# A four-stage gated block on one core: earlier V0, weights in four issues, rows spread by TensorE, folded norms and Wq, a last unit in halves

### What is the reference?

```python
# x, ctx: (8, 128, 128)
x = x + tanh(g_xattn[0]) * attention_16_heads(layernorm(x), ctx)   # q, k, v, o with biases
x = x + tanh(g_ffn[0]) * experts(layernorm(x))
x = x + tanh(g_xattn[1]) * attention_1_head(layernorm(x), ctx)     # q = x @ Wq + bq, k and v alike
x = x + tanh(g_ffn[1]) * tanh(layernorm(x) @ W @ A1 @ A2 + bias)

def experts(x2):
    weights, indices = gate(x2, Wg)             # sigmoid scores, 4 of 16, shares times 2.5
    for e in range(16):
        we = sum(weights * (indices == e), -1)
        h = silu(x2 @ W1[e].T + b1[e]) * (x2 @ W3[e].T + b3[e])
        y = y + (h @ W2[e].T + b2[e]) * we[:, None]
```

### What does the change do?

- The values (of both attentions) of the first two sequences are projected in the prologue; all values go through one bank, at steps 5, 10 and 13. The second term of the first keys is placed by DMAs that ACT issues.
- The expert weights are loaded by one issue at each of the steps 0, 11, 14 and 18, not by four in a row ahead of the steps.
- Three units, not two, are begun inside the attention steps. For units 0 and 1 a product with a broadcast column of the identity spreads the routing row, and ACT copies it out. The second norm of the second half of the sequences is made for three sequences and then for one.
- The keys of attention 2 are multiplied by a centred Wq, and the query bias product with the keys is kept beside them. x2 itself is turned, without being normalised, and the scores are scaled by each token's rstd and get the bias product in one DVE pass. In the last part, the three weights are multiplied by a centring matrix, x3 is turned as it is, and the rstd and the bias come in one DVE pass behind the product.
- The last unit is taken in two halves of its 512 columns.
- Filler products: five at step 9, four ahead of the expert loop, and two instead of four in the tail.

```diff
-STEPS_V = (1, 2, 7, 8)
-STEPS_K1 = (3, 5)
-STEPS_WF = (33, 34)
-STEP_REST = 6
+STEPS_V = (0, 5, 10, 13)
+STEPS_K1 = (4, 7)
+STEPS_W = (0, 11, 14, 18)
+STEPS_WF = (33, 34, 35)
+STEP_WQ = 14
+STEPS_M = (33, 35)
+STEP_REST = 9
...
-STARTED = 2
+STARTED = 3
...
-STEP_EXP = 43
+STEPS_SILU = (41, 44, 46)
+STEPS_WEB = (44, 45)
...
+BY_PE = 2
+LAST = 2 * E - 1
+LAST_PARTS = (slice(0, HT // 2), slice(HT // 2, HT))
...
+            if norm == 1 or (norm, k) == (2, 0):
+                return seqs_range(k)
+            return (range(HB, B - 1), range(B - 1, B))[k - 1] if norm == 2 else SETS[k]
...
+                    if term == part and (n, part) != (0, 1):
...
-            for s in range(WEB):
+            for s in range(BY_PE, WEB):
...
+            pool.tensor_scalar(centre[:, :], ident, -1.0 / D, None, ALU.add).then_inc(centred, 1)
...
-                if e == 1:
+                if e == 5:
                     add_bias(0, 1)
-                if e in (E - 4, E - 3):
-                    add_bias(1, e - (E - 4))
-            root(2, 0)
...
+                if e == E - 4:
+                    root(2, 0)
+            for h in range(HALVES):
+                add_bias(1, h)
+            for k in range(1, 3):
+                root(2, k)
...
+                    for r, term in enumerate(K_PARTS):
+                        if term == 1:
+                            act.dma_start(ks[r::ROWS, 0, :, :], parts[0][:, 1, :]).then_inc(rows_in[0], 16)
...
-            for n in range(2):
-                act.wait_ge(rows_in[n], 16 * len(Q_PARTS))
-            for c, (lo, hi) in enumerate(CHUNKS):
+
+            def load_weights(c):
+                lo, hi = CHUNKS[c]
                 act.dma_start(w_raw[:, lo:hi, :], w_big[:, lo:hi, :]).then_inc(raw_in[c], 16)
...
+                if step in STEPS_W:
+                    load_weights(STEPS_W.index(step))
...
+                if step in STEPS_WEB:
+                    n = STEPS_WEB.index(step)
+                    act.wait_ge(web_mm, n + 1)
+                    act.activation(web[:, n, :], ps[:, web_bank(n), :], ACT.Copy).then_inc(web_evac, 1)
+                if step in STEPS_SILU:
+                    silu(STEPS_SILU.index(step))
...
-            def queries(k):
-                act.wait_ge(q1_mm, k + 1)
-                act.activation(q1_t[:, set_tok(k)], ps[:, stage_bank("queries", k), set_cols(k)], ACT.Identity,
-                               bias=wa[:, A_COL + 2:A_COL + 3]).then_inc(q1_evac, 1)
-
             def exponentials(k):
                 act.wait_ge(negm1_done, k + 1)
-                for i, b in enumerate(SETS[k]):
-                    e = act.activation(pr[:, b, :], ps[:, stage_bank("scores", k), tok(i)], ACT.Exp, scale=scale1,
-                                       bias=negm1[:, 1, b:b + 1], accum_out=den1[:, 0, b:b + 1])
+                for b in SETS[k]:
+                    e = act.activation(pr[:, b, :], pr[:, b, :], ACT.Exp,
+                                       bias=negm1[:, 0, b:b + 1], accum_out=den1[:, 0, b:b + 1])
                 e.then_inc(p_done, 1)
 
...
-                act.wait_ge(f_mm, k + 1)
-                act.activation(flat(fft[:, set_seqs(k), :]), ps[:, stage_bank("last", k), set_cols(k)],
-                               ACT.Tanh).then_inc(f_tanh, 1)
-
-            high_h(0)
+                act.wait_ge(f_scaled, k + 1)
+                act.activation(fft[:, set_seqs(k), :], fft[:, set_seqs(k), :], ACT.Tanh).then_inc(f_tanh, 1)
...
+            def spread_row(e):
+
+                pe_.wait_ge(wt_evac, 1)
+                pe_.wait_ge(turned_evac, B - 1)
+                pe_.matmul(ps[:, web_bank(e), :], ident[0:E, e:e + 1].broadcast_to([E, P]), wt_t[:, half(0)],
+                           start=True, stop=True).then_inc(web_mm, 1)
...
+            def fold_keys(n, bank):
+
+                wait(pe_, m_evac, n)
+                weights = wq_c[:, :] if n < 2 else wa[:, A_COL + 2:A_COL + 3].broadcast_to([P, P])
+                pe_.matmul(ps[:, bank, :], weights, k1_t[:, half(n % 2)], start=True, stop=True).then_inc(m_mm, 1)
...
+                if step == ST_LAG:
+                    pe_.wait_ge(v_evac, 2)
+                    keep_busy(5, V_BANK)
...
+                    pe_.matmul(ps[:, V_BANK, 0:D], wb[:, W_Q1:W_Q1 + D], centre[:, :], start=True,
+                               stop=True).then_inc(wf_mm, 1)
...
+                if step == STEPS_WF[2]:
+                    pe_.wait_ge(wf_evac, 3)
+                    pe_.matmul(ps[:, 1, 0:D], centre[:, :], wf[:, 1, :], start=True, stop=True).then_inc(wf_mm, 1)
+                if step in STEPS_M:
+                    fold_keys(STEPS_M.index(step), 0)
...
-                if step in (STEP_EXP, STEP_EXP + 2):
-                    if step == STEP_EXP:
-                        pe_.wait_ge(low_done, 1)
-                        pe_.wait_ge(wt_evac, 1)
-                        pe_.wait_ge(exp_done, NG)
-                    up((step - STEP_EXP) // 2)
+                if step == STEP_N2 + 8:
+                    pe_.wait_ge(gate_evac, 1)
+                    up(0, slice(0, 1))
+                if step == STEP_N2 + 9:
+                    up(0, slice(1, 2))
+                if step == STEP_N2 + 10:
+                    turn_weights(0)
+                if step == STEP_N2 + 11:
+                    up(1, slice(0, 1))
+                    for n in range(BY_PE):
+                        spread_row(n)
+                if step == STEP_N2 + 12:
+                    up(1, slice(1, 2))
+                if step == STEP_N2 + 13:
+                    pe_.wait_ge(web_evac, 1)
+                    up(2)
...
+                for part, toks in enumerate(LAST_PARTS if u == LAST else (slice(0, HT),)):
+                    pe_.wait_ge(hi_done, u + part + 1)
+                    pe_.matmul(y[:, toks], wh[:, e, cols], hh[:, w, toks], start=False, stop=False,
+                               skip_group_check=True)
+                    pe_.matmul(y[:, toks], wl[:, e, cols], hh[:, w, toks], start=False, stop=False,
+                               skip_group_check=True)
+                    pe_.wait_ge(lo_done, u + part + 1)
+                    pe_.matmul(y[:, toks], wh[:, e, cols], hl[:, w, toks], start=False, stop=True,
+                               skip_group_check=True).then_inc(w2_done, 1)
 
...
+            def turn_x2(k):
+                pe_.wait_ge(x2_done, k + 1)
+                turn_sequences(SETS[k], stage_bank("norm 3", k), 0, x2)
+
+            def turn_x3(k):
+                pe_.wait_ge(x3_done, k + 1)
+                turn_sequences(SETS[k], stage_bank("norm 4", k), 0, x3)
+
+            def scores(k):
                 pe_.wait_ge(xn_t_ready, norm_count(3, k))
-                pe_.matmul(ps[:, stage_bank("queries", k), set_cols(k)], wb[:, W_Q1:W_Q1 + D], xn_t[:, set_tok(k)],
-                           start=True, stop=True).then_inc(q1_mm, 1)
-
-            def scores(k):
-                pe_.wait_ge(q1_evac, k + 1)
                 for i, b in enumerate(SETS[k]):
-                    m = pe_.matmul(ps[:, stage_bank("scores", k), tok(i)], q1_t[:, tok(b)], k1_t[:, tok(b)],
+                    m = pe_.matmul(ps[:, stage_bank("scores", k), tok(i)], xn_t[:, tok(b)], m_r[:, 0, tok(b)],
...
-                bank = ps[:, stage_bank("last", k), :]
-                pe_.wait_ge(var_ready, norm_count(4, k))
-                pe_.matmul(bank[:, set_cols(k)].rearrange("p (b d) -> p b d", d=D), ones_row[:, :],
-                           row_sb[0:1, 3 * D:4 * D].unsqueeze(1).broadcast_to([1, len(SETS[k]), D]), start=True,
-                           stop=True)
                 pe_.wait_ge(xn_t_ready, norm_count(4, k))
                 for i, b in enumerate(SETS[k]):
-                    m = pe_.matmul(bank[:, tok(i)], xn_t[:, tok(b)], wf[:, 1, :], start=False, stop=True,
-                                   skip_group_check=True)
+                    m = pe_.matmul(ps[:, stage_bank("last", k), tok(i)], xn_t[:, tok(b)], wf[:, 2, :], start=True,
+                                   stop=True)
...
             pe_.wait_ge(b2_in, 16)
+            pe_.wait_ge(web_evac, BY_PE)
             open_sum(0)
+            keep_busy(4, 5)
+            pe_.wait_ge(x1_done, B)
             for u in range(STARTED, 2 * E):
                 if u == E:
                     pe_.wait_ge(low_done, 2)
...
                 if u >= DOWN_LAG:
                     down(u - DOWN_LAG)
                 if u == 3:
-                    pe_.wait_ge(x1_done, B)
                     norm_turn(2, 1)
+                    norm_turn(2, 2)
                 if u == 5:
                     gate_scores(1)
-                if u == 12:
+                if u == 13:
                     turn_weights(1)
-                if u == 14:
+                if u == E:
                     open_sum(1)
+                if u in (E, E + 2):
+                    pe_.wait_ge(wt_evac, 2)
+                    fold_keys(2 + (u - E) // 2, 6)
                 if u == E + 5:
```

(97 more changed lines are left out.)

310 lines of the change are left out of this document (163 added, 147 removed).

### Where does the old version spend its time?

The page is one execution under the profiler, slowest core; times in us unless marked ns, Lnnn a source line. Parts: engine busy times, 40 slices in busy tenths (PEclk is TensorE's granted clock), DMA queues, the critical chain, the costliest instruction groups (busy, mean ns, idle before and its releaser), DMA issues.

```text
span 183.1 us, 3213 instructions
## 1 busy us (share of the span) xinstructions
PE 155.6 (85%) x1046; PEld 101.9 (56%) x1046; DVE 128.2 (70%) x336; ACT 92.8 (51%) x183; POOL 87.1 (48%) x89
## 2 busy tenths in 40 slices
PE   7756991999999898674999969999999999689873
PEld 2222551544546554443888647688888878266541
DVE  6763592878888485188679697667788767497962
ACT  3254351677778561532648625556556464713421
POOL 8354178999972000252553655466566555032030
PEclk9999998599999957997899999999999999957997
DMA  3967999400000000733244231425334310000003
GB/s 128 314 178 200 275 354 309 80 6 3 6 2 6 0 4 7 188 98 116 61 108 109 62 137 54 157 94 130 128 119 112 125 60 4 0 0 0 0 0 115
DMA packets 12175, 17.61 MB, mean 96 GB/s; under 512 B 1744, under 2 KB 7008, under 8 KB 12160
## 3 DMA queue, kind: packets, MB, share of 16 engines
q1 hardware_dynamic: 11584, 14.27, 27.5%
q10 hardware_dynamic: 576, 3.15, 5.2%
HBM read 13.61 MB, written 0.59 MB: 78 GB/s over the span
## 4 chain that ended last, share of the span: by engine, by line
PE 54%; DVE 15%; DMA 8%; ACT 7%; issue 7%; POOL 5%; POOLq 0%; SPq 0%; DVEq 0%; ACTq 0%
PE ps L673 6%; PE ps L675 6%; PE ps L674 6%; PE ps L743 4%; POOL stage L416 4%; DMA qs<-negm_low 4%; PE ps L700 4%; PE ps L786 3%; PE ps L789 3%; PE ps L787 3%; PE ps L727 3%; DVE xn L917 2%; PE ps L633 2%; DMA web_sb<-web_dram 2%; DVE ps L1008 2%
## 5 line engine op out<-in xcount | busy, mean ns | idle before, releaser
L416 POOL TENSOR_TENSOR stage<-stage,web_sb 128x512 f32<-128x512 f32 x32 | 41.2, 1290 | 51.9 <-ACT stage L494 34.0
L1000 DVE TENSOR_TENSOR hl<-ps,hh 128x512 fp32r<-128x512 f32 x32 | 22.1, 690 | 16.5 <-ACT hh L488 16.2
L673 PE MATMUL ps<-xh,wh 128*128 128x512 f32 x64 | 27.3, 427 | 6.7 <-DVE hl L1000 5.4
L488 ACT ACTIVATE hh<-ps 128x512 fp32r<-128x512 f32 x32 | 19.1, 597 | 24.8 <-DVE ps L1008 24.8
L1072 DVE TENSOR_REDUCE negm<-ps 128x4 f32<-128x512 f32 x32 | 21.7, 686 | 11.3 <-PE ps L700 10.5
L494 ACT ACTIVATE stage<-ps,bcol 128x512 f32<-128x512 f32 x32 | 22.0, 687 | 11.2 <-PE ps L675 11.1
L675 PE MATMUL ps<-xh,wl 128*128 128x512 f32 x64 | 25.5, 398 | 0.0
L674 PE MATMUL ps<-xl,wh 128*128 128x512 f32 x64 | 25.3, 396 | 0.0
L1008 DVE SCALAR_TENSOR_TENSOR ps<-ps,bcol,stage 128x512 f32<-128x512 f32 x32 | 24.1, 753 | 1.7 <-POOL stage L416 1.5
L516 ACT ACTIVATE pe<-ps 128x512 f32<-128x512 f32 x32 | 19.0, 597 | 11.1 <-PE ps L727 9.7
L366 POOL TENSOR_TENSOR rstd<-var_eps,minus_half 128x4 f32<-128x4 f32 (+1 forms) x10 | 8.9, 888 | 25.3 <-DVE var_eps L912 25.3
(11 more groups left out here) (130 smaller groups left out, 254.1 us busy)
## 6 DMA issues: line engine op xcount, KB each, us to landing
web_sb<-web_dram SPq DMA_DIRECT2D x32, 256.0 KB, 3.3
w_raw<-w_big ACTq DMA_DIRECT2D x4, 768.0 KB, 8.6
ks<-parts SPq DMA_DIRECT2D x12, 128.0 KB, 2.4
qs<-parts SPq DMA_DIRECT2D x12, 128.0 KB, 4.5
wb<-w_b SPq DMA_DIRECT2D x1, 528.0 KB, 6.2
x<-x SPq DMA_DIRECT2D x2, 256.0 KB, 4.0
ctx_sb<-ctx_t SPq DMA_DIRECT2D x2, 256.0 KB, 5.0
row_sb<-rows SPq DMA_DIRECT2D x1, 256.0 KB, 6.4
```

The costliest lines, as they stand in the source:

```text
L416: pool.tensor_tensor(sw[:, u % SRING, :], sw[:, u % SRING, :], web[:, u % WEB, :], ALU.mult).then_inc(sw_done, 1)
L488: act.activation(hh[:, w, :], ps[:, c_bank(u), :], ACT.Copy).then_inc(hi_done, 1)
L673: pe_.matmul(ps[:, bank, :], wh[:, e, cols], xh[:, half(h)], start=True, stop=False)
L1000: dve.tensor_tensor(hl[:, u % HRING, :], ps[:, c_bank(u), :], hh[:, u % HRING, :].bitcast(F32), ALU.subtract).then_inc(lo_done, 1)
```

### How long did it take before?

| what | value |
|---|---|
| time, median of 3 runs | 187.64 us (187.22 to 189.34) |
| the profiled execution's own time | 184.85 us |
| its span | 183.1 us |
| PE busy | 155.6 us, 85% |
| DVE busy | 128.2 us, 70% |
| ACT busy | 92.8 us, 51% |
| POOL busy | 87.1 us, 48% |
| mean granted TensorE clock | 0.928 |
| share of PE in the chain that ended last | 54% |
| share of DVE, DMA, ACT, POOL in it | 15%, 8%, 7%, 5% |

### What was predicted before the run?

Three places were taken to wait for something other than arithmetic: attention 1's start, the expert loop's entry and the serial tail. 4.5 + 0.5 + 5 + 3.5 - 1 = 12.5 us took 187.64 to about 175 us, range 168 to 182.

### What happened to the run time?

New time over old: 1.030, so slower.

The changed kernel took 190.94 us (190.86 to 192.85, 4 runs); the kernel before took 187.43 us (185.53 to 189.34) beside it. The ratio is 1.030, with a 95% interval of 1.024 to 1.037: 3% slower, where 175 us had been forecast. The profiled execution took 191.0 us with a span of 189.2 us, against 184.85 and 183.1 us before. Some executions of one kernel run slower than the others at a lower clock, and the ratio compares the faster ones of both kernels, so it is larger than that of the medians (1.019); the trace of before is one of the faster executions, so the traces lie 6.1 us apart and the medians 3.5.

What follows compares the result with a forecast made beforehand.

Steps and rivals of the forecast that it cites:

- The start: Start of attention 1: weights issued at four steps plus fillers save 4.5 us; moving V0 and one set of row copies "should add 0.5 us".
- The stall of 3.72 us: Start of attention 1: TensorE idle until the maxima of sequence 0 land while expert weights load; about 3 us expected back.
- The strongest counter-case of the prediction: Later weight chunks hold up small maxima copies, up to 3.72 us each; three stalls, no tail gain: about 189 us.
- the gap of the maxima: Start of attention 1: TensorE's idle time until the maxima of sequence 0 land, where filler products were to run.
- The entry of the expert loop: Idle TensorE around the routing spread: spreading two rows by TensorE, three started units and earlier normalising save 5 us.
- The tail: Serial chain at the end: scaling behind the products and the last unit in halves, against new DVE passes, net 3.5 us.
- the root of 0.70 us: Tail: the POOL root and the normalisation behind it were to leave the path, twice over, as scaling moves behind the products.
- The folding products: Expert loop, where TensorE is full: about two more large products, 1 us taken off the saving.

### Why was the prediction wrong?

The main cause of the slower time is two delays in the first half of attention 1, both from the order of DMA issues, with low TensorE clock behind them. With both undone, by one wait put back ahead of the first weight load and one constant set back from 9 to 6, the kernel took 181.73 us instead of 190.94, and the sign turned: 0.987 of the kernel before (0.978 to 0.997). That is still far from 175 us. The prediction had summed 4.5 + 0.5 us saved at the start of attention 1, 5 at the entry of the expert loop and 3.5 in the tail, less 1 for added products.

**The start, forecast at 5 us saved (3 of the stall, 1.5 of the clock, 0.5 of the earlier values and row copies), lost 7.7 us.** This is the step that failed. The stall of 3.72 us for the maxima of the first sequence did go, as the prediction said. But the change also dropped ACT's wait for the rows of the first half, and the first load of 768 KB went out 0.44 us behind the last row copy that the first step needs, before the issue of that copy had ended. The copy took 5.6 us to land instead of 2.5: TensorE stood idle for 3.31 us and then ran at 0.57 of its clock over 8 us. The prediction had not read that deleted wait as a protection. With that wait alone put back, the first scores began at 18.23 us instead of 21.22 and the kernel took 185.48 us. With the loads moved in the kernel before, the load went out 0.62 us behind that copy, the copy landed within 2.5 us, and there was no such gap (first scores at 19.23 us instead of 18.31). So 0.2 us in the time of the load goes with 3 us in the landing of the copy; that the exact time decides is read from three traces, and no run varied it by itself.

**The later step for the last terms of the second queries (STEP_REST, from 6 to 9) was not priced at all.** It looks like a shift of small work by three steps. But SP issues its copies in program order, and the maxima of the second sequence stand behind the last row copies, whose source is made at that step. They went out at 36.37 us, though they were ready at 33.5, and by then the second load was ahead of them: 3.46 us idle and a stretch at 0.68 of the clock. With the constant alone set back the kernel took 186.10 us. With the constant left at 9 and all four loads issued at the start, far from these maxima, 1.22 us of the wait remained: so about that much goes to the late issue alone, and the rest to the load beside it. The strongest counter-case of the prediction had named the mechanism (later loads hold up the copies of the maxima), but gave slower a chance of 0.04 and priced three stalls where one such stall and one for the rows were enough.

**For the second load, what decides is which is issued first.** In the three kernels where it went out 1.2 to 2.1 us ahead of the maxima of sequence 1, TensorE waited for them for 3.0 to 3.5 us; in the three where it went out 0.7 us behind them, not at all. The order does not decide alone: the fourth load went out 0.8 us ahead of the low maxima of sequence 3 in the changed kernel and in the one with both delays undone, these took 3.6 and 3.5 us to land, and TensorE waited 0.2 us at most, because it had other products until then. Nor is going out first enough for a copy: the last row of the first queries went out 0.44 us ahead of the first load and took 5.6 us. The loads were issued by ACT, the copies by SP. The Trainium skill says the same in DMA: Bandwidth & Descriptors, section Issuing engines are not separate DMA queues: copies started by different engines run on the same 16 DMA engines and interleave; the landing times here agree.

**The clock is part of the price, but not all of it hangs on a gap.** In the changed kernel the granted clock was full until TensorE had stood idle for 3.31 us, then at the lower of its two levels, 1.2 and not 2.4 GHz, for most of 22 to 30 us, and again from about 39.5 us, behind the gap of 3.46 us. With that second gap removed, by the constant alone or by both edits, the clock of 30 to 50 us was full, so this stretch belongs to its gap. With the first gap removed the clock still fell, at 20 to 22 us: over 22 to 30 us it was 0.85, 0.80, 0.65 and 0.66 in four kernels without that gap, against 0.57 with it. The trace offers a cause. The change takes the products of the first values out of the steps behind step 0, where they had filled TensorE's waits for the maxima that DVE makes. From 18.2 to 22 us, before and with both delays undone (window, us, busy PE, PEld, DVE, ACT, POOL, clock, DMA share, GB/s):

```profile
18.20:22.00 3.80, 3.69 (x26) 2.36 (x26) 2.45 (x4) 1.08 (x2) 0.00 (x1) 1.00 0.95 250
```

```profile
18.20:22.00 3.80, 2.64 (x23) 1.19 (x21) 3.08 (x5) 0.03 (x1) 0.00 (x0) 0.97 0.97 236
```

TensorE is busy for 2.6 of 3.8 us in all four kernels, in pieces with idle time of 0.76 and 0.20 us between them, and for 3.7 us before, where the clock stayed full over 22 to 30 us. The prediction had booked this move as a saving of 0.5 us. No run put the products back, so this is read from the trace, not shown. The Trainium skill, in TensorE: Matmul & The Clock Gate, section What's actually happening, calls the throttled state the default, which activity releases; that the clock fell behind the two gaps and came back as TensorE worked on agrees. The five fillers at step 9 ran at 31 us, when TensorE had been busy for 10 us, so they stood in no gap. The prediction counted on them in the gap of the maxima. The nine fillers at the start end 3.31 us ahead of step 0.

**The entry of the expert loop, forecast at 5 us saved, lost 3.6 us.** From x1 of sequence 0 to the second half of unit 3 it is 45.7 us instead of 42.1, and 44.7 us in the run with both delays undone. More started units were to fill TensorE's idle time there, and that did not come: TensorE still waited 2.96 us for the first unit's hl, against 3.37 before. Beginning three units inside attention 1 puts their products ahead of the last sequence's output in TensorE's order. From the last exponential of attention 1 to the last x1 it takes 14.8 us instead of 10.1. About 6.8 us of that are at low clock, against 3.4 before, which is worth some 1.7 us (an estimate: half of the difference). The routing weights were ready at 79.96 us, and TensorE turned them at 83.1, since products of unit 0 stood ahead; before, they were turned 0.05 us after they were ready. Moving the last norm behind the first unit brought no gain (182.21 against 181.73 us), so that order is not the main cause. The units' place was not varied by itself: that it costs time is read from the trace, not shown.

Another 2.2 us of the loss come earlier, between x1 of sequences 3 and 4: 6.66 us instead of 4.48, the same with both delays undone. There the chain that ended last runs through DVE, in the changed kernel

```profile
66.07 0.59 DVE m_r L1109
66.66 2.22 DVE xn L1011 x4
68.89 0.69 issue
69.58 0.69 DVE m_r L1109
```

and before, with POOL idle and no such copies,

```profile
58.74 1.12 DVE L917 TENSOR_SCALAR xn<-x,mv,rstd 128x128 f32<-128x128 f32 x4 [0.46 <-POOL rstd L366]
```

The copies of the folded keys (m_r, 0.68 us each) stand in DVE's order on both sides of the norm of the first half, whose four passes take 3.08 us beside POOL. The prediction had priced the folding in products of TensorE alone. This too is read from the trace; no run moved these copies.

**The tail, forecast at 3.5 us saved, gained 4.9 us** (25.0 to 20.1 us from the last expert product to the end). The mechanism was right and the size too small, though the root of 0.70 us did not leave the path as the prediction said. No run took its parts one by one. The clock averaged 0.81 over the tail before and 0.84 in the changed kernel, so up to 1.5 us of the gain may be clock (an estimate from these two).

**The folding products, forecast at 1 us lost in the expert loop, cost nothing that shows there**: from unit 3 to the last product it took 73.1 us instead of 73.4.

### What carries over to other kernels?

A wait that is deleted with a moved load may be what keeps the load behind copies that the next stage needs: ask, for every large load, which small copies are in flight or about to be issued, and issue it once those have landed that the next stage has no other work to cover. In an in-order issue queue, find everything that stands behind a copy whose source moves to a later step. Price each stall of TensorE with the stretch of low clock after it, and place fillers by where the gap is in the trace after the change, not by where it was. Ask of products that are moved to an earlier place which waits they had filled.

### What was not expected of the hardware?

- A load of 768 KB issued 1.2 to 2.1 us ahead of two small copies of the maxima cost TensorE 3.0 to 3.5 us of idle time. Issued 0.7 us behind them it cost none, and 0.8 us ahead of a later low part that other work covered, 0.2 us at most.
- A load of 768 KB issued by ACT 0.44 us behind a row copy of 128 KB by SP went with 5.6 and 6.3 us to the copy's landing in two kernels. Issued 0.62 us behind it, or 2 us and more, it went with 2.4 to 2.5 us.
- Four normalising passes of 128 x 128 on DVE took 1.12 us with POOL idle, and 3.02 to 3.08 us beside POOL's elementwise work. In the changed kernel POOL still split expert weights at 66.5 us, when the norm of the first half ran:

```profile
66.46 0.51 POOL L420 CAST wh<-w_raw 128x384 fp32r<-128x384 f32 x1
66.58 3.08 DVE L1011 TENSOR_SCALAR xn<-x,mv,rstd 128x128 f32<-128x128 f32 x4
```

The Trainium skill's SBUF — State Buffer, section Who interferes with whom, says that such passes can take the port pair that DVE shares with GpSimd and block one another. The numbers here agree, and no run here isolates it.
- The two edits gained 5.5 and 4.8 us, though the idle gaps that they removed were 3.31 and 3.46 us. The rest, 1.3 to 2.2 us each, is of the size that fewer microseconds at low clock give back; it was not measured by itself.
- The clock fell at 20 to 22 us in four kernels in which TensorE had been idle for at most 0.8 us at a time since 18.2 us (0.80 and 0.85 over 22 to 30 us in two, 0.65 and 0.66 in the others). It lasted longer in some executions than in others, and no run shows why. TensorE had been busy for 2.6 of the 3.8 us from 18.2 to 22 us, in short pieces; before, for 3.7 us, and there the clock stayed full.
